# Threshold selection in a transformer block on one core: the minimum over partitions by TensorE transposes and a VectorE minimum instead of GpSimd's all-reduce

## Chip, core and metric

The kernel runs on 1 core of one Trainium2 chip. The metric is the device time of one execution in microseconds (us); lower is better. The engines are named TensorE (PE in the rows, PEld for its weight loads), VectorE (DVE), ScalarE (ACT), GpSimd (POOL) and SyncE (SP). Each engine takes its instructions in program order; between engines the order is set by semaphores that the kernel counts by hand.

## What is computed

16 images of 128 x 128 are cut into 64 patches each, embedded to 192 features, joined by a class token, and passed through one attention block (12 heads) and one feed-forward block (192 to 768 to 192). The two weight matrices of the feed-forward block are made ternary first. That is the part the change is about:

```python
def _sparse_ternary_linear(x, W, b, sparsity):
    absW = jnp.abs(W)
    scale = jnp.mean(absW)
    thresh = jnp.quantile(absW, sparsity)
    q = jnp.sign(W) * (absW > thresh).astype(W.dtype)
    return jnp.einsum('bnd,hd->bnh', x, q * scale) + b

h = _layernorm(x, ln1_g, ln1_b)
h = _sparse_ternary_linear(h, W1, b1, sparsity)
h = jax.nn.gelu(h)
h = _layernorm(h, ln2_g, ln2_b)
h = _sparse_ternary_linear(h, W2, b2, sparsity)
```

The quantile lies between two neighbouring values of the sorted magnitudes, the lower one and the next one above it, weighed by the fraction.

## The kernel before, in words

The tokens are worked in 8 tiles of 128 rows (two images each), and a small ninth tile holds the 16 class tokens (`CLS`). Attention runs as a software pipeline over the 8 tiles: in step `s` TensorE spreads the softmax of tile `s` (`spread`), projects a later tile, and contracts the output of tile `s - 2` (`combine`). VectorE weighs (`weigh`), sums (`sum_dots`), inverts (`invert_att`) and takes the output of `combine` into h1 (`take_out`, `stats_mid`, `aggr_mid`). GpSimd computes between them: `plus_one` after `sum_dots`, `attend` (the product oT, line 941) after `invert_att`, and `rstd_mid` after `aggr_mid`. `norm_mid` on VectorE then gives the normalised tile yn.

The feed-forward part of a tile starts with `turn_yn` (TensorE transposes yn), `take_yT` (ScalarE scales it and writes its first bf16 part, semaphore `y_first`), a split into two more bf16 parts (tile 0 on GpSimd: `split_y_0`, lines 953 to 956; later tiles on VectorE: `split_y`), then `hidden` (36 matmuls of 128 columns) and `contract` on TensorE.

Beside the attention the quantile is found: 31 rounds of bisection by counting with TensorE, which give the lower value `s_lo` per matrix, in every partition. Then, in step s = 6 (`TILES - 2`) of VectorE's program, `smallest_above(0)` and `smallest_above(1)` (line 1328) give for each of the 128 partitions and each matrix the smallest magnitude above `s_lo`: `sel[:, 0, :]`, 128 x 2. The minimum over the partitions must then be in every partition. Before, VectorE negates it (`negate_next`, line 1334) and GpSimd takes the maximum over all partitions (`partition_all_reduce`, line 1034), which stands in GpSimd's program behind `attend(5)` and ahead of `split_y_0`. The result goes to VectorE's `choose_next` (line 1352), and by `take_chosen`, `weigh_chosen`, `threshold`, `negative_threshold` to the four ternary operations of the first matrix (`negatives_1` and `ternary_1`, two halves each, lines 1382 and 1388), which `hidden(0)` needs. `ternary_2` (lines 1392, 1394) makes the second matrix ternary, behind `invert_att(6)` in VectorE's order.

The order on each engine is written out by hand. On VectorE around the change: `smallest_above(1)`, `take_out(4)`, `negate_next`, `stats_mid(4)`, `compare_counts`, `row_max(7)`, `aggr_mid(4)`, `choose_low`, `weigh(6)`, `norm_mid(0)`, `soft_scale(7)`, `choose_next`, ..., the ternary operations, `sum_dots(6)`, `norm_mid(1)`, `invert_att(6)`, `ternary_2`, `weigh(7)`, `split_y(1)`. On TensorE in step 7: `combine(5)`, `turn_yn(0)`, `spread(7)`, `hidden(0)`, `turn_yn(1)`, `combine(6)`, `hidden(1)`. On GpSimd: `attend(5)`, the all-reduce, `split_y_0`, `rstd_mid(4)`, `plus_one(6)`, `attend(6)`.

## Time and profile before

| | |
|---|---|
| median of 3 runs | 202.11 us (202.07 to 205.03) |
| the profiled execution | 204.15 us, of which 202.4 is the span from the first to the last instruction |
| mean granted TensorE clock | 0.882 of full speed |
| TensorE (PE) busy | 160.6 us, 79% of the span |
| VectorE (DVE) busy | 147.4 us, 73% |
| ScalarE (ACT) busy | 97.4 us, 48% |
| GpSimd (POOL) busy | 70.7 us, 35% |

No engine is busy all the time; the stages have different limits. The chain of work that ended last gives 45% of the span to TensorE, 28% to VectorE, 11% to "issue", which is time in which an engine waited for nothing that the profile shows, 6% to GpSimd and 5% to transfers. Times in the rows below count from the first instruction; "start us, us" is the start of an instruction and its duration. Neighbouring instructions of one engine overlap a little, since the end of one and the start of the next are pipelined.

### The profile page before, as it was taken

What the parts mean: (1) busy time and instruction counts of PE and PEld (TensorE: products, weight loads), DVE (VectorE), ACT (ScalarE), POOL (GpSimd) and SP (SyncE); (2) the same over time, 40 slices, a digit from 0 to 9 for tenths busy, and PEclk for the clock granted to TensorE, in tenths of its full rate; (3) what the DMA queues carried; (4) which work ended last, traced back from release to release, by engine and by line L of the source; (5) the groups of instructions that cost most, each with busy time, mean ns of one, the idle gap of its engine ahead of it and who ended that gap; (6) DMA issues with size and microseconds to landing.
All of it is one profiled execution on the core that took longest, in us unless ns stands there. A gap on an engine that the chain in (4) does not pass through costs nothing.

```text
span 202.4 us, 4413 instructions
## 1 busy us (share of the span) xinstructions
PE 160.6 (79%) x1613; PEld 146.1 (72%) x1613; DVE 147.4 (73%) x452; ACT 97.4 (48%) x241; POOL 70.7 (35%) x154
## 2 busy tenths in 40 slices
PE   0847999986378969999999997651569899999980
PEld 0747999865268859988787887641569799997980
DVE  1444556686687997499999899987396578888561
ACT  2065645744765275568677614060069025574330
POOL 0011335466920013042323244300855255343652
PEclk9999999998555675599999997899589999999996
DMA  5799900000000000000000000000000000010001
GB/s 194 306 388 306 321 3 0 5 0 0 3 1 0 5 0 2 3 0 0 3 2 3 2 3 0 0 3 2 0 0 3 0 0 22 20 23 19 22 23 42
DMA packets 4392, 8.75 MB, mean 43 GB/s; under 512 B 1073, under 2 KB 2385, under 8 KB 4370
## 3 DMA queue, kind: packets, MB, share of 16 engines
q1 hardware_dynamic: 3506, 6.63, 10.3%
q10 hardware_dynamic: 864, 1.84, 2.5%
q8 instruction: 13, 0.21, 0.5%
q14 instruction: 9, 0.07, 0.1%
HBM read 7.66 MB, written 0.80 MB: 42 GB/s over the span
## 4 chain that ended last, share of the span: by engine, by line
PE 45%; DVE 28%; issue 11%; POOL 6%; DMA 5%; ACT 2%; ACTq 0%; DVEq 0%; POOLq 0%
PE ps_w L457 5%; DMA w2f_sb<-in_w_t 5%; PE ps_b L575 4%; PE ps_t L593 4%; PE ps_o L593 4%; PE ps_c L403 4%; PE ps_w L575 3%; PE ps_b L428 3%; PE ps_l L428 3%; PE ps_o L505 3%; DVE wp L1253 3%; PE ps_b L490 3%; DVE cmask L1138 2%; DVE cmask L1136 2%; DVE ds L1266 2%
## 5 line engine op out<-in xcount | busy, mean ns | idle before, releaser
L457 PE MATMUL ps_w<-hT_all,wqkv_sb 96*128 96x128 f32 (+1 forms) x192 | 32.8, 324 | 0.0
L457 PEld LDWEIGHTS ps_w<-hT_all,wqkv_sb 96*128 96x128 f32 x192 | 28.4, 226 | 0.8 <-issue 0.3
L403 PEld LDWEIGHTS ps_c<-twos_bf,cmask 128*128 128x128 bf16 x359 | 13.2, 101 | 18.2 <-DVE cmask L1138 11.4
L403 PE MATMUL ps_c<-twos_bf,cmask 128*128 128x1 bf16 x359 | 14.2, 166 | 13.7 <-DVE cmask L1138 8.6
L505 PE MATMUL ps_o<-wout_sb,oT 128*128 128x192 f32 x96 | 21.5, 365 | 1.0 <-DVE h L1281 1.0
L716 ACT ACTIVATE signs<-hi,cand 128x896 bf16<-128x896 uint16 x15 | 15.6, 1043 | 7.8 <-DVE cand L1126 7.3
L490 PE MATMUL ps_b<-pi,ri_sb 128*128 128x132 f32 x96 | 18.1, 333 | 1.5 <-DVE pi L1242 1.5
L716 ACT ACTIVATE signs<-lo,cand 128x896 bf16<-128x896 uint16 x16 | 16.6, 1036 | 5.2 <-DVE cand L1126 4.3
L1120 DVE TENSOR_SCALAR rise<-ps_c,qs 128x2 f32<-128x2 f32 x31 | 6.6, 214 | 17.0 <-PE ps_c L413 16.5
L505 PEld LDWEIGHTS ps_o<-wout_sb,oT 128*128 128x128 f32 x96 | 17.1, 209 | 1.1 <-issue 1.1
L490 PEld LDWEIGHTS ps_b<-pi,ri_sb 128*128 128x128 f32 x96 | 15.8, 233 | 1.8 <-DVE pi L1242 1.7
L928 POOL TENSOR_TENSOR att<-ds,inv_sum 128x12 f32<-128x12 f32 x8 | 1.7, 210 | 43.5 <-DVE ds L1266 43.5
L575 PE MATMUL ps_w<-y_parts,w1q 96*128 96x128 bf16 (+3 forms) x144 | 10.9, 243 | 6.4 <-POOL y_parts L956 6.4
L575 PEld LDWEIGHTS ps_w<-y_parts,w1q 96*128 96x128 bf16 (+1 forms) x144 | 10.3, 109 | 6.6 <-issue 6.6
L428 PE MATMUL ps_o<-tokw_sb,x_sb 128*128 128x192 f32 x36 | 9.4, 418 | 5.7 <-DMA x_sb<-in_x_t 5.7
L941 POOL TENSOR_TENSOR oT<-wp,att 128x768 f32<-128x768 f32 x8 | 12.2, 1530 | 3.8 <-DVE att L1273 3.8
L792 ACT ACTIVATE yT<-ps_l,gb_s 96x128 f32<-96x128 f32 x8 | 3.2, 448 | 21.1 <-PE ps_l L548 21.1
L899 POOL TENSOR_SCALAR rs<-mv 128x1 f32<-128x1 f32 (+1 forms) x9 | 3.6, 403 | 26.8 <-DVE mv L1172 26.8
L428 PEld LDWEIGHTS ps_o<-tokw_sb,x_sb 128*128 128x128 f32 x36 | 8.2, 254 | 5.7 <-issue 5.7
L1435 DVE TENSOR_REDUCE gsum<-glsq 128x128 f32<-128x768 f32 (+1 forms) x8 | 11.8, 1475 | 0.0
L722 ACT CAST part<-ps_c 128x2 f16<-128x2 f32 x32 | 5.1, 161 | 13.7 <-PE ps_c L403 13.4
L593 PE MATMUL ps_t<-w2g,gl 128*128 128x193 f32 x60 | 11.0, 332 | 0.0
(201 smaller groups left out, 415.2 us busy)
## 6 DMA issues: line engine op xcount, KB each, us to landing
x_sb<-in_x_t SPq DMA_DIRECT2D x8, 384.0 KB, 13.3
out<-fin SPq DMA_DIRECT2D x16, 48.0 KB, 2.0
tokw_sb<-in_tok_w ACTq DMA_DIRECT2D x1, 576.0 KB, 4.7
w1f_sb<-in_w_flat SPq DMA_DIRECT2D x1, 576.0 KB, 8.3
w2f_sb<-in_w_t ACTq DMA_DIRECT2D x1, 576.0 KB, 9.4
wqkv_sb<-in_w_qkv SPq DMA_DIRECT2D x1, 576.0 KB, 13.9
wout_sb<-in_w_out SPq DMA_DIRECT2D x1, 576.0 KB, 16.3
w1t_sb<-in_w_t SPq DMA_DIRECT2D x1, 576.0 KB, 16.3
```

What stands on the lines that cost most here:

```text
L403: last = nc.tensor.matmul(cnt_part[:, m:m + 1], cmask[:, m, k * P:(k + 1) * P], twos_bf[:, both:both + 1], start=(k == 0), stop=(k == chun ...
L428: last = nc.tensor.matmul(dst, x_sb[:, t, k, :], tokw_sb[:, k, :], start=(k == 0), stop=(k == C - 1))
L457: last = nc.tensor.matmul(ps_w[:, c // 3, (c % 3) * n:(c % 3 + 1) * n], wqkv_sb[:, k, c * P:(c + 1) * P], hT_all[:, k, at:at + n], start=( ...
L490: last = nc.tensor.matmul(ps_b[:, c // 3, (c % 3) * 2 * (SEQ + 1):(c % 3 + 1) * 2 * (SEQ + 1)], hrows_sb[:, c, :], pi[:, :, :].rearrange(" ...
L505: last = nc.tensor.matmul(ps_o[:, 0:D], oT[:, t % 2, c, :], wout_sb[:, c, :], start=(c == 0), stop=(c == C - 1))
L575: last = nc.tensor.matmul(hidden_bank(t)[:, c // 3, (c % 3) * n:(c % 3 + 1) * n], w1q[0:rows, k, c * P:(c + 1) * P], y_parts[0:rows, t % 2 ...
L593: nc.tensor.matmul(dst[0:n, 0:D + 1], gl[:, ht % 2, c, at:at + n], w2g[:, c, :], start=(c == 0), stop=(c == C - 1))
L716: nc.scalar.activation(signs[:], keys[:, 1, ONES_COLS:], ACT.Sign, bias=cand[:, 1:2], scale=-1.0, accum_out=part[:, 1:2])
L941: nc.gpsimd.tensor_tensor(dst, src[:, :, 0:PATCHES], att[:, 2, :].unsqueeze(2).to_broadcast([P, 12, PATCHES]), ALU.mult)\
L1120: nc.vector.tensor_scalar(rise[:], cnt_all, col(8), step(r), ALU.is_le, ALU.mult)\
L1253: nc.vector.tensor_tensor(wp[:, t % 2], w_s[:, t % 2], spread_view()[:, :, :, 0:SEQ], ALU.mult)\
L1435: nc.vector.tensor_reduce(gsum[:, t % 2, 0:n], glsq[:, t % 2, :, 0:n].rearrange("p c n -> p n c"), AX.X, ALU.add).then_inc(gsum_ready, 1)
```

## The change

The negation and the all-reduce go. TensorE transposes, for each of the two matrices, the column of 128 minima, read as 128 equal columns (a broadcast with stride 0), so that every partition of a PSUM bank (`ps_t`, free at this time) holds all 128 minima (`spread_next`). VectorE then takes the minimum along the row, 2 x 128 elements (`least_next`), straight into `sel[:, 2, :]`. Since nothing is negated any more, `choose_low` computes 1 - x in place of x - 1. The counts of the semaphores move with it.

```diff
--- before.py
+++ after.py
@@ -531,6 +531,14 @@
                                             start=(c == 0), stop=(c == C - 1))
                 last.then_inc(rows_done, 1)
 
+            def spread_next():
+
+                pe.wait_ge(next_ready, 2)
+                for m in range(2):
+                    last = nc.tensor.transpose(ps_t[:, m * P:(m + 1) * P],
+                                               sel[:, 0, m:m + 1].to_broadcast([P, P]), ident)
+                last.then_inc(next_all, 1)
+
             def turn_yn(t):
 
                 pe.wait_ge(yn_ready, t + 1)
@@ -650,6 +658,7 @@
                 if s >= 2:
                     combine(s - 2, range(0, early))
                 if not ahead:
+                    spread_next()
                     turn_yn(0)
                 at = C - 1 if s == 1 else 1
                 spread(s, range(0, at))
@@ -1028,11 +1037,6 @@
                     rstd_mid(t - 2)
                 plus_one(t)
                 attend(t)
-                if t == LAST_ROUNDS:
-
-                    pool.wait_ge(next_ready, 1)
-                    nc.gpsimd.partition_all_reduce(sel[:, 2, :], sel[:, 1, :], P, bass.bass_isa.ReduceOp.max)\
-                        .then_inc(next_all, 1)
             rstd_mid(TILES - 2)
             rstd_mid(TILES - 1)
             rstd_mid(CLS)
@@ -1327,11 +1331,7 @@
                 dve.wait_ge(mask_ready, ROUNDS + 1)
                 nc.vector.tensor_tensor_reduce(out=wide[:, m, :], in0=cmask[:, m, :], in1=absw[:, m, :],
                                                scale=1.0, scalar=BIG, op0=ALU.add, op1=ALU.min,
-                                               accum_out=sel[:, 0, m:m + 1]).then_inc(select_step, 1)
-
-            def negate_next():
-                dve.wait_ge(select_step, 6)
-                nc.vector.tensor_scalar(sel[:, 1, :], sel[:, 0, :], -1.0, None, ALU.mult).then_inc(next_ready, 1)
+                                               accum_out=sel[:, 0, m:m + 1]).then_inc(next_ready, 1)
 
 
             def compare_counts():
@@ -1341,30 +1341,35 @@
                     .then_inc(select_step, 1)
 
             def choose_low():
-                dve.wait_ge(select_step, 7)
+                dve.wait_ge(select_step, 5)
                 nc.vector.tensor_tensor(sel[:, 4, :], sel[:, 3, :], s_lo, ALU.mult).then_inc(select_step, 1)
-                nc.vector.tensor_scalar(sel[:, 5, :], sel[:, 3, :], 1.0, None, ALU.subtract).then_inc(select_step, 1)
+                nc.vector.tensor_scalar(sel[:, 5, :], sel[:, 3, :], -1.0, 1.0, ALU.mult, ALU.add).then_inc(select_step, 1)
                 nc.vector.tensor_scalar(sel[:, 8, :], s_lo, col(6), None, ALU.mult).then_inc(select_step, 1)
 
+            def least_next():
+
+                dve.wait_ge(next_all, 1)
+                nc.vector.tensor_reduce(sel[:, 2, :], ps_t[:, 0:2 * P].rearrange("p (m k) -> p m k", m=2),
+                                        AX.X, ALU.min).then_inc(select_step, 1)
+
             def choose_next():
-                dve.wait_ge(next_all, 1)
                 dve.wait_ge(select_step, 9)
                 nc.vector.tensor_tensor(sel[:, 6, :], sel[:, 5, :], sel[:, 2, :], ALU.mult).then_inc(select_step, 1)
 
             def take_chosen():
+                dve.wait_ge(select_step, 10)
+                nc.vector.tensor_tensor(sel[:, 7, :], sel[:, 4, :], sel[:, 6, :], ALU.add).then_inc(select_step, 1)
+
+            def weigh_chosen():
                 dve.wait_ge(select_step, 11)
-                nc.vector.tensor_tensor(sel[:, 7, :], sel[:, 4, :], sel[:, 6, :], ALU.add).then_inc(select_step, 1)
-
-            def weigh_chosen():
+                nc.vector.tensor_scalar(sel[:, 9, :], sel[:, 7, :], col(3), None, ALU.mult).then_inc(select_step, 1)
+
+            def threshold():
                 dve.wait_ge(select_step, 12)
-                nc.vector.tensor_scalar(sel[:, 9, :], sel[:, 7, :], col(3), None, ALU.mult).then_inc(select_step, 1)
-
-            def threshold():
+                nc.vector.tensor_tensor(sel[:, 10, :], sel[:, 8, :], sel[:, 9, :], ALU.add).then_inc(select_step, 1)
+
+            def negative_threshold():
                 dve.wait_ge(select_step, 13)
-                nc.vector.tensor_tensor(sel[:, 10, :], sel[:, 8, :], sel[:, 9, :], ALU.add).then_inc(select_step, 1)
-
-            def negative_threshold():
-                dve.wait_ge(select_step, 14)
                 nc.vector.tensor_scalar(sel[:, 11, :], sel[:, 10, :], -1.0, None, ALU.mult).then_inc(select_step, 1)
 
             def above(m, n=P):
@@ -1377,7 +1382,7 @@
             def negatives_1(half):
                 if half == 0:
                     dve.wait_ge(ffn_in, 16 * N_FFN)
-                    dve.wait_ge(select_step, 15)
+                    dve.wait_ge(select_step, 14)
                 cols = hid_half(half)
                 nc.vector.tensor_scalar(w1neg[:, :, cols], w1t_sb[:, :, cols], below(0, HALF), None, ALU.is_lt)\
                     .then_inc(tern_step, 1)
@@ -1569,7 +1574,6 @@
             place_norms(s + 1)
             smallest_above(1)
             take_out(s - 2)
-            negate_next()
             stats_mid(s - 2)
             compare_counts()
             row_max(s + 1)
@@ -1578,6 +1582,7 @@
             weigh(s)
             norm_mid(0)
             soft_scale(s + 1)
+            least_next()
             choose_next()
             take_out(s - 1)
             take_chosen()
```

On GpSimd, the rows from the product oT of tile 5 to the split of tile 0 (yT, y_parts, y_rest), before:

```order
L941 TENSOR_TENSOR oT<-wp,att 128x768 [waits out_done,wp_ready,att_ready]
L944 TENSOR_TENSOR ocls<-wp,att 128x6x2
L1034 ISA
L1034 ISA sel<-sel 128x2 [waits next_ready]
L953 ISA
L953 TENSOR_TENSOR y_parts<-yT,y_parts 96x2x128 [waits y_first]
L954 TENSOR_TENSOR y_rest<-yT,y_parts 96x256
```

and of the changed kernel:

```order
L950 TENSOR_TENSOR oT<-wp,att 128x768 [waits out_done,wp_ready,att_ready]
L953 TENSOR_TENSOR ocls<-wp,att 128x6x2
L962 TENSOR_TENSOR y_parts<-yT,y_parts 96x2x128 [waits y_first]
L963 TENSOR_TENSOR y_rest<-yT,y_parts 96x256
L965 TENSOR_TENSOR y_parts<-y_rest,y_parts 96x2x128 [waits y0_step]
```

The three ISA rows are gone: the all-reduce and the two rows without operands, one ahead of it and one behind it on the split's line.

On TensorE, step 7 of the changed kernel from `combine(5)` (ps_o) to `hidden(0)` (ps_w):

```order
L505 MATMUL ps_o<-wout_sb,oT 128x192 [waits h1_ready,oT_ready]
L505 MATMUL ps_o<-wout_sb,oT 128x192 x5
L538 MATMUL ps_t<-ri_sb,sel 128x128 [waits next_ready]
L538 MATMUL ps_t<-ri_sb,sel 128x128
L556 MATMUL ps_c<-ri_sb,yn 96x128 [waits gb_ready,yn_ready]
L556 MATMUL ps_c<-ri_sb,yn 96x128
L490 MATMUL ps_b<-pi,ri_sb 128x132 [waits inv_sum_ready,pi_ready]
L490 MATMUL ps_b<-pi,ri_sb 128x132 x5
L583 MATMUL ps_w<-y_parts,w1q 128x128 [waits tern_step,b1_in_w1q,w_copied,y0_step,y_first]
```

The two rows of line 538 are new; the others stand as before.

On VectorE, the changed kernel from `weigh(6)` to `take_chosen`:

```order
L1257 TENSOR_TENSOR wp<-w_s,ps_b 128x780 [waits ocls_ready,w_copied,spread_done]
L1259 TENSOR_TENSOR wwp<-wsq,ps_b 128x780
L1263 COPY inv_sum<-ps_b 128x12 [waits att_step]
L1420 TENSOR_SCALAR yn<-h,mv,rs 128x192 [waits rs1_step]
L1237 RECIPROCAL rsm<-sm 128x2 [waits exp_done]
L1352 TENSOR_REDUCE sel<-ps_t 128x2 [waits next_all]
L1357 TENSOR_TENSOR sel<-sel 128x2 [waits select_step]
L1285 TENSOR_TENSOR h<-ps_o,h 128x192 [waits bias_in_h0,out_done]
L1361 TENSOR_TENSOR sel<-sel 128x2 [waits select_step]
```

Line 1352 is new; the wait for `next_all`, which `choose_next` had, is now on it. The negation stood further up, behind `take_out(4)`, and is gone.

## Rows read from the trace of the kernel before

**Rows 1.** Chain that ended last: start us, us, what.

```profile
135.77 5.87 issue
141.64 0.66 POOL y_parts L953
...
145.15 0.23 DVE att L1273
...
151.64 2.20 PE ps_b L575 x36
```

**Rows 2.** Instructions in time order, GpSimd, 126 to 154 us; in brackets idle before, releaser.

```profile
126.79 1.50 POOL L941 TENSOR_TENSOR oT<-wp,att 128x768 f32<-128x768 f32 x1 [0.51 <-DVE att L1273]
...
134.03 0.37 POOL L1034 PARTITION_ALL_REDUCE sel<-sel  x1 [5.57 <-issue]
...
143.01 0.66 POOL L956 TENSOR_TENSOR y_parts<-y_rest,y_parts 96x256 bf16<-96x256 f32 x1
...
144.62 0.21 POOL L928 TENSOR_TENSOR att<-ds,inv_sum 128x12 f32<-128x12 f32 x1
...
145.46 1.91 POOL L941 TENSOR_TENSOR oT<-wp,att 128x768 f32<-128x768 f32 x1 [0.35 <-DVE att L1273]
...
153.65 0.21 POOL L928 TENSOR_TENSOR att<-ds,inv_sum 128x12 f32<-128x12 f32 x1 [4.08 <-DVE ds L1266]
```

**Rows 3.** Lines 1034 and 953, pool configurations: count, ns min/median/max, first and last start.

```profile
L1034 POOLq MODIFY_POOL_CONFIG  x2: 4/4/4, 128.4 to 128.5; - x2
...
L953 POOLq MODIFY_POOL_CONFIG  x2: 82/82/83, 134.4 to 134.4; - x2
```

**Rows 4.** Instructions in time order, VectorE, 126 to 149 us.

```profile
126.83 1.49 DVE L1402 TENSOR_SCALAR gb_s<-ln2gb_sb,w_scale 128x12 f32<-128x12 f32 x1
...
131.02 0.28 DVE L1228 TENSOR_REDUCE nmx<-ps_l 128x2 f32<-128x130 f32 x1
...
134.44 0.16 DVE L1352 TENSOR_TENSOR sel<-sel 128x2 f32<-128x2 f32 x1 [0.60 <-POOL sel L1034]
...
135.90 0.62 DVE L1382 TENSOR_SCALAR w1neg<-w1t_sb,sel 96x768 bf16<-96x768 f32 x1
...
138.13 1.02 DVE L1388 SCALAR_TENSOR_TENSOR w1q<-w1t_sb,sel,w1neg 96x768 bf16<-96x768 f32 x1
139.07 0.96 DVE L1266 TENSOR_REDUCE ds<-wwp 128x12 f32<-128x780 f32 x1
...
145.29 0.75 DVE L1392 TENSOR_SCALAR w_work<-w2f_sb,sel 128x1152 f32<-128x1152 f32 x1
146.08 2.51 DVE L1394 SCALAR_TENSOR_TENSOR w_work<-w2f_sb,sel,w_work 128x1152 f32<-128x1152 f32 x1
```

**Rows 5.** Instructions in time order, TensorE, 130 to 148 us.

```profile
130.74 2.19 PE L505 MATMUL ps_o<-wout_sb,oT 128*128 128x192 f32 x12 [0.99 <-DVE h L1281]
133.81 0.42 PE L548 MATMUL ps_c<-ri_sb,yn 128*96 128x128 f32 x2 [0.89 <-DVE yn L1415]
135.72 1.62 PE L490 MATMUL ps_b<-pi,ri_sb 128*128 128x132 f32 x12 [1.49 <-DVE pi L1242]
143.77 4.00 PE L575 MATMUL ps_w<-y_parts,w1q 96*128 96x128 bf16 x36 [6.43 <-POOL y_parts L956]
```

**Rows 6.** Stretches: length, busy us (instructions) by engine, granted clock, DMA share, GB/s.

```profile
74.00:86.00 12.00, 11.87 (x105) 11.30 (x106) 7.84 (x28) 6.59 (x20) 2.33 (x4) 0.50 0.01 2
...
137.40:141.00 3.60, 0.00 (x0) 0.00 (x0) 2.88 (x5) 0.00 (x0) 0.00 (x0) 1.00 0.00 0
141.00:143.70 2.70, 0.00 (x0) 0.00 (x0) 0.00 (x0) 0.00 (x0) 1.95 (x3) 0.53 0.00 0
143.70:147.60 3.90, 3.83 (x37) 3.86 (x38) 2.42 (x3) 0.00 (x0) 3.32 (x6) 0.50 0.00 0
151.60:194.40 42.80, 42.20 (x427) 39.55 (x427) 31.13 (x66) 21.70 (x39) 19.44 (x53) 1.00 0.06 14
```

**Rows 7.** Line 1153, VectorE: ns min/median/max, start, form.

```profile
L1153 DVE SCALAR_TENSOR_TENSOR wide<-w_work,hi_top,w1f_sb x1: 1419/1419/1419, 66.1 to 66.1; 128x1152 f32<-128x1152 f32 x1
```

More of the change, by code:

```diff
@@ L1354, in take_chosen @@
             def take_chosen():
-                dve.wait_ge(select_step, 11)
+                dve.wait_ge(select_step, 10)
                 nc.vector.tensor_tensor(sel[:, 7, :], sel[:, 4, :], sel[:, 6, :], ALU.add).then_inc(select_step, 1)
             def weigh_chosen():
-                dve.wait_ge(select_step, 12)
+                dve.wait_ge(select_step, 11)
                 nc.vector.tensor_scalar(sel[:, 9, :], sel[:, 7, :], col(3), None, ALU.mult).then_inc(select_step, 1)
             def threshold():
-                dve.wait_ge(select_step, 13)
+                dve.wait_ge(select_step, 12)
                 nc.vector.tensor_tensor(sel[:, 10, :], sel[:, 8, :], sel[:, 9, :], ALU.add).then_inc(select_step, 1)
             def negative_threshold():
-                dve.wait_ge(select_step, 14)
+                dve.wait_ge(select_step, 13)
                 nc.vector.tensor_scalar(sel[:, 11, :], sel[:, 10, :], -1.0, None, ALU.mult).then_inc(select_step, 1)
```

## The prediction

> **What bounds the kernel now.** I read four views in this order: the chain of work that ended last, the instructions in order of time on GpSimd, VectorE and TensorE around the selection, the source lines of the two GpSimd instructions beside the removed one, and TensorE's granted clock by stretch. The engines take turns in setting the pace, so busy shares decide nothing; the stretch from 130 to 152 us does.
>
> In the chain the longest piece of that stretch is 5.87 us of nothing from 135.77 [rows 1]. Ahead of it ScalarE writes the first part of yT of tile 0, behind it GpSimd starts `split_y_0` at 141.64. GpSimd's own rows tell why: ahead of the all-reduce it sat idle for 5.57 us, and the operation itself took 0.37 (to 134.40); the split came 7.24 later, although its input was there at 135.77 [rows 1, 2]. Both gaps end in "issue", not on another engine, and in each a pool configuration stands: at 128.4 on the all-reduce's line, where GpSimd had just gone idle, and at 134.4 on the split's line, the moment the all-reduce was done [rows 3]. So GpSimd swaps its program for the all-reduce and back. That it is not slow merely after a long rest shows at 153.65: 4.08 idle, and the releaser is VectorE's `sum_dots` [rows 2]. The Trainium skill's "GPSIMD Engine Reference", section "2.1 Instruction dispatch", says that the first call to a freshly loaded kernel pays a code load of about 6 us which no instruction in the profile shows; the two gaps here are of that size.
>
> What waits on the late split: GpSimd is in order, so `rstd_mid(4)`, then `plus_one(6)` at 144.62 [rows 2], then VectorE's `invert_att(6)`, which starts at 145.15 though VectorE had finished `sum_dots(6)` at 140.03 [rows 1, 4]. From there VectorE is at work without a rest until `split_y(1)`, and TensorE's `hidden(1)` starts at 151.64 [rows 1]. From 151.6 to 194.4 TensorE is busy 42.20 of 42.80 us at clock 1.00 [rows 6]: whatever `invert_att(6)` gains passes to the end. `hidden(0)` also waits for the split, until 143.77 [rows 5], but it is off that path: VectorE's work up to 151.5 hides it.
>
> **The change, part by part.**
>
> *Two transposes on TensorE.* They stand behind `combine(5)` and ahead of `turn_yn(0)`; behind their wait are queued `turn_yn(0)`, `spread(7)` and `hidden(0)`. `combine(5)` started when VectorE had done `take_out(4)`, which stands behind `smallest_above(1)`, and ends at 130.74 + 2.19 = 132.93, so the wait is already met. The nearest row is a pair of transposes with 96 columns, 0.42; with 128 columns I take 0.5. They end at 133.4, and `turn_yn(0)` waits for VectorE's `norm_mid(0)` until 133.81 [rows 5]. Cost nothing; cover 0.4 us. Without the cover `turn_yn(0)`, `take_yT(0)` and all behind it would shift by what is over.
>
> *The minimum on VectorE.* 2 x 128 elements from PSUM. A reduction of 130 took 0.28, one of 780 took 0.96 [rows 4]: 0.28 + 126 x 0.68/650 = 0.41. It starts where VectorE stood idle for 0.60 ahead of `choose_next` (133.84 to 134.44 [rows 4]). So `choose_next` comes at 134.25, 0.2 earlier than before. Even at 0.96, the far bound, it would be only 0.36 later. The negation that goes has 2 elements per partition, like `choose_next` with its 0.16 [rows 4]; the changed signs of `choose_low` keep the number of operations. Both cost nothing.
>
> *GpSimd loses the all-reduce and both swaps.* With nothing in between, the split starts at y_first, 135.77 + 0.08. Its three operations took 143.67 - 141.64 = 2.03, so it could end at 137.9, and `rstd_mid(4)` (what lies between 143.67 and 144.62) at 138.85. Then `plus_one(6)` waits for `sum_dots(6)`, which VectorE ends at 140.03 - 0.2 = 139.83. From `plus_one` to `invert_att` it took 145.15 - 144.62 = 0.53, with 0.08 to start: 140.44 in place of 145.15. **Undisturbed gain: 4.7 us.**
>
> *What the earlier split meets.* This is the term that the rows don't show at its place. Before, the split ran while VectorE was idle; now it falls on the four ternary operations (two of 0.62, two of 1.02, from 135.90 to 139.15 [rows 4]). The rows show that such pairs exclude each other. VectorE's `gb_s`, 12 elements, took 1.49 at 126.83 and ended at 128.32, just behind the oT product of GpSimd (126.79 to 128.29) [rows 2, 4]. And `ternary_2` took 2.51 at 146.08 under oT, where the same operation over 1152 columns at line 1153 took 1.42 [rows 4, 7]. There GpSimd held on for 1.29 after VectorE's issue and VectorE lost 1.09, so 0.2 overlap. In the other direction oT, issued under an operation that ended at 146.04, ended at 147.37: 1.33 later, against a normal 1.50, so 0.17 overlap [rows 2, 4]. They take turns, so each of the three split operations (0.66) gets in between two ternary ones. Price for VectorE: 0.66 - 0.2 - 0.17 = 0.3 each, about 1.0 together. Bounds: nothing, if they do not exclude one another, and 3 x 0.66 = 2.0 if nothing overlaps. If instead GpSimd were held back until the last ternary operation (138.95), it would be through with split and `rstd_mid(4)` at 141.9, and the gain would be 2.7: the same lower bound. I take 1.0, since both handovers are measured on operations of this kind.
>
> Sum: 4.7 - 1.0 = **3.7 us**, with 2.7 and 4.7 as bounds. Against the profiled execution: span 202.4 to 198.7, its whole time 204.15 to about 200.4. The median of the runs shown, 202.11, is that of executions without the profiler, and to it I apply the same difference: **198.4 us**.
>
> **A rule that speaks against the change.** The removed operation itself is short, 0.37 on GpSimd, and what replaces it is 0.41 on VectorE and 0.5 on TensorE. The Trainium skill's "VectorE: DVE Perf Modes", section "Rules for kernel authors", sends a reduction along the partition axis to GpSimd. By the rule the time would not fall, by the rows it falls, since the idle time on either side is 12.8 us and the operation 0.37.
>
> **The rivals.**
> - *No meeting on the SBUF side.* 4.7 gained: 197.4. For it: GpSimd's split has small tiles. Against it: the two rows above. Chance 0.14.
> - *TensorE's clock falls at a worse place.* Before, TensorE rested from 137.3 [rows 5]; the granted clock was still 1.00 up to 141.0, then 0.53, and 0.50 under `hidden(0)` [rows 6], where it was hidden. Now `hidden(0)` starts near 139.1, so the rest is half as long, but two of some 2 us follow, around `combine(6)`. If the clock is low when `hidden(1)` starts, that costs the difference between `hidden(0)` at 0.50 (3.8 of busy time between 143.7 and 147.6 [rows 6]) and `hidden(1)` at 1.00 (2.2 [rows 1]), 1.6: 200.0. Chance 0.14.
> - *The gap stays, or only the operations' own time counts.* If GpSimd's start at 141.64 were not due to the swap, or if the replaced and the replacing operations were all there is (0.41 against a wait of 0.60 on VectorE), nothing moves: 202.1. That is where the Trainium skill's rule named above would put it. Against it: the built order of GpSimd has no swap left between `attend(5)` and the split. Chance 0.04.
> - *Slower: the clock stays low from `hidden(1)` on.* In the stretch from 74 to 86 us TensorE was busy 11.87 of 12 us and the clock still stood at 0.50 [rows 6]. A low stretch loses 1.6 of 3.8, or 0.42 of itself; 12 us of it would cost 5.1: 203.5. It decides from 3.7/0.42 = 8.8 us on, and makes the kernel slower by 2% (4.0 us) from 18 us on. Against it: before, the clock came back during `hidden(0)` and `combine(6)`. Chance 0.06, half of it beyond 2%.
>
> **How the numbers follow.** The forecast, meetings at 0 to 2 us with 1.0 as the likeliest, has 0.62: 198.4, its own range 197.7 to 199.5. The range reaches down to the case without meetings, 0.2 lower for a better fit of the pieces, and up to the clock's price with the same margin: 197.2 to 200.2. That leaves out the last two rivals and a part of the second. 2% (4.0 us, 198.1), about what a measurement of this kernel can tell from no change, lies inside the forecast: three tenths of it (0.19) and the case without meetings (0.14) are faster, 0.33. Slower 0.03, the rest, 0.64, within.
>
> **What the changed profile would show.** GpSimd: no pool configuration between `attend(5)` and the split, and the split starts near 135.85, waiting on ScalarE instead of "issue". If it is later by several us, the main step is wrong. VectorE: the minimum near 133.8 at about 0.4, no wait ahead of it; the four ternary operations together about 1 us longer, with the second and third split operations also drawn out; `invert_att(6)` near 141.4 with little idle time ahead. TensorE: transposes done by 133.5, `turn_yn(0)` still at 133.8; `hidden(0)` near 139.1, `hidden(1)` near 147.9; the stretch from `hidden(1)` to the last `contract` again 42.8 long at 1.00. A later `turn_yn(0)`, ternary operations drawn out by over 2 us, or a clock below 1.00 behind `hidden(1)` would each break the sum, and the first place where the times leave these says which.

## The result

| | before | after |
|---|---|---|
| median of 20 executions each | 203.69 us (202.07 to 205.46) | 201.93 us (199.93 to 203.56) |
| profiled execution, its span | 204.15, 202.4 | 201.58, 199.5 |
| mean granted TensorE clock | 0.882 | 0.895 |
| busy: TensorE, VectorE, ScalarE, GpSimd | 160.6, 147.4, 97.4, 70.7 | 159.9, 148.6, 97.3, 71.6 |

The ratio after to before is 0.9934, with a 95% interval of 0.9905 to 0.9962: 0.8 to 1.9 us faster, which is less than 2%. (The ratio, and the comparisons of spans below, leave out executions more than 1.5% above the fastest of their kernel; the medians do not.) The forecast of 198.4 is 3.5 too low, and 201.93 lies above the range of 197.2 to 200.2; a change within 2% had the largest chance, 0.64. Part of that is the base: 202.11 was the median of three executions, twenty gave 203.69. The larger part is the gain: 1.3 by the ratio and 1.8 by the medians, where 3.7 was forecast.

The changed kernel's GpSimd in order of time (columns as in [rows 2]):

```profile
135.01 0.95 POOL L962 TENSOR_TENSOR y_parts<-yT,y_parts 96x256 bf16<-96x256 f32 x1 [7.38 <-ACT y_parts L804]
135.92 1.38 POOL L963 TENSOR_TENSOR y_rest<-yT,y_parts 96x256 f32<-96x256 f32 x1
137.37 0.86 POOL L965 TENSOR_TENSOR y_parts<-y_rest,y_parts 96x256 bf16<-96x256 f32 x1
...
140.00 0.28 POOL L937 TENSOR_TENSOR att<-ds,inv_sum 128x12 f32<-128x12 f32 x1 [0.25 <-DVE ds L1270]
```

Both gaps of [rows 2] are gone. GpSimd still rests for 7.38 us ahead of the split, but now ScalarE ends the wait, at the moment it has written its part. The three operations of the split, 2.03 long before, now take 3.22 (135.01 to 138.23), and `plus_one(6)` waits for VectorE's `sum_dots(6)`, as forecast.

VectorE of the changed kernel in order of time:

```profile
132.91 0.40 DVE L1352 TENSOR_REDUCE sel<-ps_t 128x2 f32<-128x256 f32 x1
133.34 0.16 DVE L1357 TENSOR_TENSOR sel<-sel 128x2 f32<-128x2 f32 x1
...
134.81 0.61 DVE L1387 TENSOR_SCALAR w1neg<-w1t_sb,sel 96x768 bf16<-96x768 f32 x1
135.46 1.31 DVE L1393 SCALAR_TENSOR_TENSOR w1q<-w1t_sb,sel,w1neg 96x768 bf16<-96x768 f32 x1
136.69 1.02 DVE L1387 TENSOR_SCALAR w1neg<-w1t_sb,sel 96x768 bf16<-96x768 f32 x1
137.75 1.30 DVE L1393 SCALAR_TENSOR_TENSOR w1q<-w1t_sb,sel,w1neg 96x768 bf16<-96x768 f32 x1
138.97 0.95 DVE L1270 TENSOR_REDUCE ds<-wwp 128x12 f32<-128x780 f32 x1
...
140.61 0.23 DVE L1277 RECIPROCAL att<-att 128x12 f32<-128x12 f32 x1 [0.39 <-POOL att L939]
```

The minimum took 0.40 and waited for nothing. The ternary operations, 0.62, 1.01, 0.61, 1.02 before [rows 4], are now 0.61, 1.31, 1.02, 1.30, and `invert_att(6)` hardly waits. TensorE and its clock tell what the forecast did not have:

```profile
129.90 2.19 PE L505 MATMUL ps_o<-wout_sb,oT 128*128 128x192 f32 x12 [0.99 <-DVE h L1285]
131.92 0.38 PE L538 MATMUL ps_t<-ri_sb,sel 128*128 128x128 f32 x2
132.97 0.42 PE L556 MATMUL ps_c<-ri_sb,yn 128*96 128x128 f32 x2 [0.67 <-DVE yn L1420]
...
138.34 2.20 PE L583 MATMUL ps_w<-y_parts,w1q 96*128 96x128 bf16 x36 [2.08 <-POOL y_parts L965]
...
142.88 3.27 PE L505 MATMUL ps_o<-wout_sb,oT 128*128 128x192 f32 x12 [2.13 <-POOL oT L950]
147.10 3.88 PE L583 MATMUL ps_b<-y_parts,w1q 96*128 96x128 bf16 x36 [0.95 <-DVE y_parts L1432]
```

The same kernel by stretches (columns as in [rows 6]):

```profile
141.00:142.50 1.50, 0.00 (x0) 0.00 (x0) 1.47 (x2) 1.45 (x4) 1.50 (x1) 1.00 0.00 0
142.50:144.00 1.50, 1.12 (x6) 1.12 (x7) 1.50 (x2) 1.49 (x2) 1.50 (x2) 0.96 0.00 0
144.00:145.50 1.50, 1.50 (x6) 1.50 (x6) 1.50 (x3) 1.47 (x4) 0.86 (x3) 0.50 0.00 0
...
148.50:150.00 1.50, 1.50 (x17) 1.50 (x15) 0.76 (x2) 0.00 (x0) 0.46 (x3) 0.50 0.00 0
150.00:151.00 1.00, 1.00 (x13) 1.00 (x11) 0.00 (x0) 0.00 (x0) 1.00 (x1) 0.64 0.06 16
151.00:194.00 43.00, 42.24 (x404) 39.48 (x402) 30.93 (x65) 18.92 (x32) 19.34 (x57) 1.00 0.07 15
```

Before, `hidden(0)` ran at half clock (4.00 for 36 matmuls [rows 5]), where it was hidden, and `hidden(1)` took 2.20 [rows 1]. Now `hidden(0)` takes 2.20, TensorE rests for 2.13 ahead of `combine(6)`, and from 144 on, while `combine(6)` runs, the granted clock is 0.50, which is 1.2 of 2.4 GHz. It is still low under `hidden(1)`, which everything after it waits for and which takes 3.88.

### The profile page after: what moved, and what is told of

It is laid out like the page before. It is cut to its first block, busy times and chain, and to the rows that moved or that the text cites. A ratio compares the mean times of both kernels' runs of the same rounds, so it can differ in the third digit from the quotient of the medians.

```text
span 199.5 us, 4411 instructions
## 1 busy us (share of the span) xinstructions
PE 159.9 (80%) x1615; PEld 145.2 (73%) x1615; DVE 148.6 (74%) x452; ACT 97.3 (49%) x241; POOL 71.6 (36%) x153
## 3 DMA queue, kind: packets, MB, share of 16 engines
q10 hardware_dynamic: 864, 1.84, 2.4%
## 4 chain that ended last, share of the span: by engine, by line
PE 46%; DVE 32%; issue 9%; POOL 6%; DMA 4%; ACT 2%; ACTq 0%; DVEq 0%; POOLq 0%
PE ps_w L457 5%; PE ps_b L583 5%; PE ps_t L601 4%; PE ps_o L601 4%; DMA q_sb<-in_sparsity 4%; PE ps_c L403 4%; PE ps_o L505 4%; PE ps_b L490 3%; PE ps_w L583 3%; PE ps_b L428 3%; DVE wp L1257 3%; DVE cmask L1142 2%; DVE cmask L1140 2%; DVE ds L1270 2%; DVE cand L1130 2%
## 5 line engine op out<-in xcount | busy, mean ns | idle before, releaser
L505 PE MATMUL ps_o<-wout_sb,oT 128*128 128x192 f32 x96 | 22.5, 377 | 3.1 <-POOL oT L950 2.1
L505 PEld LDWEIGHTS ps_o<-wout_sb,oT 128*128 128x128 f32 x96 | 17.7, 214 | 3.5 <-POOL oT L950 2.4
L490 PE MATMUL ps_b<-pi,ri_sb 128*128 128x132 f32 x96 | 18.6, 342 | 1.2 <-DVE pi L1246 1.2
L490 PEld LDWEIGHTS ps_b<-pi,ri_sb 128*128 128x128 f32 x96 | 16.4, 242 | 1.6 <-DVE pi L1246 1.5
L428 PE MATMUL ps_o<-tokw_sb,x_sb 128*128 128x192 f32 x36 | 8.9, 401 | 5.5 <-DMA tokw_sb<-in_tok_w 5.5
L428 PEld LDWEIGHTS ps_o<-tokw_sb,x_sb 128*128 128x128 f32 x36 | 7.6, 237 | 5.5 <-issue 5.5
L583 PE MATMUL ps_b<-y_parts,w1q 96*128 96x128 bf16 (+1 forms) x144 | 10.5, 240 | 1.0 <-DVE y_parts L1432 1.0
L583 PEld LDWEIGHTS ps_b<-y_parts,w1q 96*128 96x128 bf16 (+1 forms) x144 | 10.0, 110 | 1.5 <-issue 1.4
L583 PE MATMUL ps_w<-y_parts,w1q 96*128 96x128 bf16 (+3 forms) x144 | 9.1, 221 | 2.1 <-POOL y_parts L965 2.1
```

Of the source, the lines that this page charges most:

```text
L428: last = nc.tensor.matmul(dst, x_sb[:, t, k, :], tokw_sb[:, k, :], start=(k == 0), stop=(k == C - 1))
L490: last = nc.tensor.matmul(ps_b[:, c // 3, (c % 3) * 2 * (SEQ + 1):(c % 3 + 1) * 2 * (SEQ + 1)], hrows_sb[:, c, :], pi[:, :, :].rearrange(" ...
L505: last = nc.tensor.matmul(ps_o[:, 0:D], oT[:, t % 2, c, :], wout_sb[:, c, :], start=(c == 0), stop=(c == C - 1))
L583: last = nc.tensor.matmul(hidden_bank(t)[:, c // 3, (c % 3) * n:(c % 3 + 1) * n], w1q[0:rows, k, c * P:(c + 1) * P], y_parts[0:rows, t % 2 ...
```

## Where the gain went: one clock for all traces

The stretch up to the selection takes a different time in each execution, whatever the kernel: `smallest_above(1)` ended between 127.5 and 131.1 in the traces of this case. So the table counts from that end (in the changed kernel's trace 129.48), in us, worked out from the rows of each trace. "Last" is the end of TensorE's last operation.

| kernel | ternary end | `invert_att(6)` | `hidden(1)` starts | it takes | last |
|---|---|---|---|---|---|
| before | 8.84 | 14.84 | 21.33 | 2.20 | 66.35 |
| after | 9.57 | 11.13 | 17.62 | 3.88 | 64.32 |
| after, second trace (e2_after) | 11.28 | 12.83 | 19.32 | 2.20 | 64.33 |
| after, third trace (e13_after_2) | 10.56 | 12.12 | 18.61 | 2.20 | 63.63 |
| after, fourth trace (e14_after_3) | 9.57 | 11.13 | 17.62 | 2.20 | 62.64 |
| e1_busy | 11.27 | 12.84 | 19.33 | 2.20 | 64.36 |
| e3_swap_here | 8.58 | 14.59 | 21.09 | 2.20 | 66.10 |
| e4_swap_early | 9.56 | 11.13 | 17.61 | 3.91 | 64.34 |
| e5_thin_split | 8.58 | 10.14 | 16.63 | 3.15 | 63.29 |
| e6_before_busy | 9.06 | 15.47 | 21.96 | 2.20 | 66.99 |
| e9_turn_first | 9.58 | 11.14 | 17.63 | 2.20 | 62.64 |
| e10_first_busy | 9.58 | 11.14 | 17.63 | 2.20 | 62.65 |
| e12_first_busy_2 | 9.57 | 11.13 | 17.62 | 2.20 | 62.64 |
| e11_sum_first | 10.31 | 10.71 | 17.20 | 2.20 | 62.23 |

In the trace of after and in e14_after_3, `invert_att(6)` comes 14.84 - 11.13 = 3.71 earlier than before, and so does `hidden(1)`. That is the forecast's 3.7. (Before has a single trace here; e3 and e6, whose GpSimd swaps stand at the same place, end at 66.10 and 66.99, so the 66.35 of before is good to some 0.6.) The theory tested below: the swap was worth 4.7 and the meetings took 1.0 back, as forecast; then TensorE's clock takes up to 1.7 of the rest, at one of two places. The rival: the meetings (GpSimd's split and VectorE's ternary operations holding each other up), or the transposes as such, cost more than the sum allowed.

## The experiments

**The changed kernel again, three times.** No edit; e2_after has twelve executions, the other two one each.

> The changed kernel as it is, on the same chip as the others. Theory 1: the ratio to before is 0.990 to 0.996; in this execution hidden(1) takes either some 3.9 us, with a granted clock near 0.5, or 2.2 with 1.00, and the span differs by that. Theory 2: hidden(1) and the clock under it say nothing of the span.

Measured: ratio 0.9925 (0.9882 to 0.9968), again a small gain. Its trace lost as much as the first, but at another place: the span does not go with `hidden(1)` alone, as had been expected. TensorE of e2_after in order of time:

```profile
120.44 2.20 PE L505 MATMUL ps_o<-wout_sb,oT 128*128 128x192 f32 x12
...
122.95 1.15 PE L490 MATMUL ps_b<-pi,ri_sb 128*128 128x132 f32 x8
126.31 1.08 PE L475 MATMUL ps_l<-wsq,invm 128*32 128x65 f32 x24 [2.22 <-DVE invm L1224]
127.95 4.18 PE L505 MATMUL ps_o<-wout_sb,oT 128*128 128x192 f32 x12 [0.56 <-DVE h L1285]
131.92 0.63 PE L538 MATMUL ps_t<-ri_sb,sel 128*128 128x128 f32 x2
...
146.85 2.20 PE L583 MATMUL ps_b<-y_parts,w1q 96*128 96x128 bf16 x36 [0.55 <-issue]
```

And VectorE's minimum in the same trace:

```profile
132.59 0.42 DVE L1352 TENSOR_REDUCE sel<-ps_t 128x2 f32<-128x256 f32 x1 [1.55 <-PE ps_t L538]
```

Here TensorE rested for 2.22 between `spread(6)` (line 490) and the softmax logits of tile 7 (line 475, at 126.31), and the granted clock was 0.50 under `combine(5)`: 4.18 in place of 2.19. The two transposes stand behind it, so the minimum waits 1.55, and the ternary operations end 1.7 later than in the first trace. Then `hidden(1)` runs at full clock, and the sum is the same, 64.33 against 64.32.

> The changed kernel, a further execution with its trace; expected as for the one before it.

The one before it is e13_after_2:

> The changed kernel, one more execution with its trace. Theory: the last operation of TensorE comes 62.65 us after the end of smallest_above(1) (neither combine(5) nor hidden(1) on a low clock), 64.3 (one of them) or 66.0 (both), and nothing in between; time around the span 2.05 to 2.2.

The fourth trace is the forecast's undisturbed case: the granted clock was 0.50 from 141 to almost 148, under `combine(6)`, and nothing waited for it. TensorE of e14_after_3 in order of time:

```profile
139.20 2.41 PE L583 MATMUL ps_w<-y_parts,w1q 96*128 96x128 bf16 x36 [2.09 <-POOL y_parts L965]
141.41 0.63 PE L556 MATMUL ps_l<-ri_sb,yn 128*96 128x128 f32 x2
143.75 4.21 PE L505 MATMUL ps_o<-wout_sb,oT 128*128 128x192 f32 x12 [1.70 <-POOL oT L950]
147.96 2.20 PE L583 MATMUL ps_b<-y_parts,w1q 96*128 96x128 bf16 x36
```

`combine(6)` took 4.21 and ended just when `hidden(1)` could start, at 17.62 on the common count: last 62.64, 3.71 ahead of before. The third trace lies between, with `combine(5)` at 3.57 and the minimum waiting 0.94 (last 63.63). So it is not all or nothing, as had been expected of these two: a clock that comes back in the middle of `combine(5)` gives a part. Against the one trace of before the gain of the four is 2.03, 2.02, 2.72 and 3.71, 2.6 in the mean.

**Keeping TensorE busy.** Matmuls on constants into a free bank (`keep_busy`, its definition left out here), ahead of `hidden(0)`, `combine(6)` and `hidden(1)`; the first of them wait for the minimum, so as not to overwrite its bank:

```diff
+            pe.wait_ge(select_step, 9)
+            keep_busy(26)
             hidden(0)
             turn_yn(1)
+            keep_busy(26)
             combine(TILES - 2, range(C))
+            keep_busy(28)
             hidden(1)
```

> The changed kernel with matmuls of no use on TensorE (bf16, 128 columns, into ps_t, which nobody reads until beta_row): 26 ahead of hidden(0), 26 ahead of combine(6), 28 ahead of hidden(1), where it rested for about 2 us each. Theory 1 (the low clock under combine(6) and hidden(1) takes back 1.7 of the 3.7 us): clock 1.00 from 127 on, hidden(1) 2.2 us in place of 3.88, combine(6) 2.1 in place of 3.27, hidden(1) starts 3.7 earlier than before relative to smallest_above(1) as in the changed kernel, ratio to before 0.984 to 0.988. Theory 2 (the loss is not the clock: the executions of the changed kernel are longer somewhere else): ratio stays at 0.993 or gets worse by what the added matmuls push back.

Measured: 0.9903 (0.9863 to 0.9944), between the two theories: 0.984 to 0.988 had been expected of the first. In its trace (of the longest of its twelve executions, but with the same loss at the same place as e2_after) `hidden(1)` does take 2.20, as expected, but `combine(5)`, ahead of the filler, took 4.18 and the minimum waited 1.55: last 64.36. The filler removes the one place and leaves the other. With the second trace this is why the transposes themselves were tried next.

**The transposes ahead of `combine(5)`.** `spread_next` moves up, so that the minimum no longer waits for `combine(5)`. e9 is this alone, e10 and e12 (one kernel, run twice) have the filler of e1 too.

e9's edit:

```diff
+                if not ahead:
+                    spread_next()
                 if s >= 2:
                     combine(s - 2, range(0, early))
                 if not ahead:
-                    spread_next()
                     turn_yn(0)
```

> The changed kernel with the two transposes ahead of combine(5) instead of behind it. Theory (in executions in which combine(5) falls on a low clock, 4.2 us in place of 2.2, the transposes behind it come 1.7 us too late and the minimum waits for them): the minimum has no wait on TensorE in any execution, and from the end of smallest_above(1) to the first ternary operation there are 5.3 to 5.5 us, where the changed kernel has 5.3 with combine(5) at 2.2 and 7.0 with combine(5) at 4.2; combine(5) starts at most 0.4 later; ratio to before 0.985 to 0.991. Rival (the transposes ahead hold up combine(5) and turn_yn(0) by as much): ratio 0.992 or more.

> The transposes ahead of combine(5) and the added matmuls ahead of hidden(0), combine(6) and hidden(1), both. Theory (the low clock takes back the gain at two places, under combine(5) and under hidden(1), in some executions at the one, in others at the other): hidden(1) 2.2, no wait of the minimum, ratio 0.981 to 0.987, that is the 3.7 us of the forecast. Rival: if only one of the places matters, the ratio is that of the better of the two single edits.

> The kernel with transposes ahead of combine(5) and the added matmuls again. Theory (from the end of smallest_above(1) on it is 3.7 us shorter than before in every execution; that its first six executions gained only 2.2 on the mean lies in the stretch ahead of that, which no edit touches and whose length differs by execution): the last operation of TensorE 62.6 to 62.7 after smallest_above(1), spans spread over 3 us or more like those of before, ratio 0.981 to 0.988. Rival (the added matmuls or the order cost something that the stretch behind smallest_above(1) does not show): spans again within 1 us, ratio 0.989 or more.

In the traces both losses are gone. In e10 `combine(5)` took 2.87, partly at low clock, without a wait at the minimum, and all three end at 62.64 or 62.65. The times followed only in part: e9 0.996 (0.9916 to 1.0005), e10 0.9896 (0.9859 to 0.9932), e12 0.9834 (0.9778 to 0.9889). For e10 and e9 that misses what was expected; e12 lies where it was expected, with spans spread over 2.3 us in place of 3 or more. e10 and e12 are one kernel, so the difference between them shows how much six executions leave to the stretch ahead of the selection: in e10's trace `smallest_above(1)` ended at 131.0, the second latest of the fourteen. Their mean spans are 2.3 and 3.7 shorter than those of before on the same chip, 3.0 between them, against 1.7 for e2_after. That points the way the theory says. For e9, whose traced execution lost nothing and whose spans are only 1.5 shorter, I have no explanation that a trace shows; without the filler the clock may be low under `hidden(1)` in its other executions, which is not shown.

**The swap put back, with nothing depending on it.** An all-reduce of a constant, at its old place (e3) or where GpSimd has long nothing to do, ahead of the attention (e4, the same call ahead of the loop over the tiles). e3's edit, without the line that makes `spare`:

```diff
                 attend(t)
+                if t == LAST_ROUNDS:
+                    nc.gpsimd.partition_all_reduce(spare[:], neg_half[:], P, bass.bass_isa.ReduceOp.max)
```

> The changed kernel, with an all-reduce over one column of constants that nobody reads put back into GpSimd's program between attend(5) and the split of tile 0, without any wait on VectorE. Theory 1 (the two program swaps are what was removed): pool configurations return on both lines, the split starts at about 127.6 + 5.6 + 0.4 + 7.2 = 140.8 (from the span's start, 135.0 without it), hidden(0) some 5.8 us later, and the whole gain goes: ratio 0.998 to 1.005. Rival (the gain came from the shorter way of the minimum to choose_next, or from the all-reduce no longer waiting for VectorE): the split starts within 1 us of 135, ratio as for the changed kernel.

> The same all-reduce that nobody reads, but put at GpSimd's long rest ahead of plus_one(0) (about 57 to 74 us). Theory 1 (a swap costs only what waits behind it): about 13 us of swaps and operation lie in a rest of 17 us, plus_one(0) starts as before, ratio within 0.003 of the changed kernel. Rival (GpSimd is slower after a swap, or the loading disturbs the other engines): ratio 0.998 or more.

GpSimd of e3_swap_here in order of time:

```profile
134.64 0.38 POOL L1042 PARTITION_ALL_REDUCE spare<-neg_half  x1 [5.78 <-issue]
141.79 0.66 POOL L963 TENSOR_TENSOR y_parts<-yT,y_parts 96x256 bf16<-96x256 f32 x1 [6.77 <-issue]
```

No engine waits for this all-reduce's result, and still both gaps are back (5.78 and 6.77), `invert_att(6)` is at 14.59 as before, and the time is that of before: 1.004 (0.9992 to 1.0087). The whole gain on the path is the swap; transposes and minimum in place of the all-reduce's value are worth nothing of it. e4, by contrast, is faster than before, 0.9893 (0.9851 to 0.9936), and its path is that of after to 0.02 us. Within 0.003 of the changed kernel had been expected; e2_after on the same chip has 0.9925, which is 0.0032 or 0.6 us off, 0.25 of them by the time around the span (below). GpSimd of e4_swap_early in order of time:

```profile
61.93 0.38 POOL L1034 PARTITION_ALL_REDUCE spare<-neg_half  x1 [5.79 <-issue]
73.77 0.21 POOL L938 TENSOR_TENSOR att<-ds,inv_sum 128x12 f32<-128x12 f32 x1 [11.46 <-DVE ds L1272]
```

In the same trace, of the source line of that second operation (columns as in [rows 3]):

```profile
L938 POOLq MODIFY_POOL_CONFIG  x2: 83/83/83, 62.3 to 62.3; - x2
```

The way back begins at 62.3, as soon as the all-reduce is done, and the first ordinary operation at 73.77 waits for VectorE, not for "issue": the rest of 17.6 us, from 56.14 to 73.77, hides the swap whole. The Trainium skill's "GPSIMD Engine Reference", section "2.1 Instruction dispatch", gives about 6 us for the first call of a freshly loaded kernel; the gaps into the all-reduce agree, 5.57 to 5.80 here. The way back, where an operation was waiting for it, took 6.77 to 7.64.

**Fewer columns in the split.** To see what its meeting with the ternary operations costs, GpSimd splits 4 of the 128 columns per half; tile 0 then goes on with less exact parts. The first of the three operations; the others change alike, and a memset at the start sets the other columns to zero:

```diff
-                nc.gpsimd.tensor_tensor(second, yT[:, 0, :, 0:P], first, ALU.subtract).then_inc(y0_step, 1)
+                nc.gpsimd.tensor_tensor(second, yT[:, 0, :, 0:4], first, ALU.subtract).then_inc(y0_step, 1)
```

> The changed kernel, with the split of tile 0 on GpSimd done for 4 of 128 columns only (the other columns of the second and third part are zeros set at the start, so tile 0 is computed from less exact parts). Theory (split and ternary operations exclude each other; 1.0 us of VectorE): the four ternary operations take 0.62, 1.02, 0.61 and 1.02 again in place of 0.61, 1.31, 1.02 and 1.30, sum_dots(6) ends some 1.0 earlier after smallest_above(1) than in the changed kernel, invert_att(6) 0.8 to 1.0 earlier; ratio lower than the changed kernel's by up to 0.005. Rival (the ternary operations are slow for another reason, such as TensorE or ScalarE reading at the same time): they stay at 1.3, 1.0 and 1.3.

VectorE of e5_thin_split in order of time:

```profile
136.01 0.62 DVE L1388 TENSOR_SCALAR w1neg<-w1t_sb,sel 96x768 bf16<-96x768 f32 x1
136.66 1.01 DVE L1394 SCALAR_TENSOR_TENSOR w1q<-w1t_sb,sel,w1neg 96x768 bf16<-96x768 f32 x1
137.60 0.61 DVE L1388 TENSOR_SCALAR w1neg<-w1t_sb,sel 96x768 bf16<-96x768 f32 x1
138.25 1.01 DVE L1394 SCALAR_TENSOR_TENSOR w1q<-w1t_sb,sel,w1neg 96x768 bf16<-96x768 f32 x1
...
140.82 0.23 DVE L1278 RECIPROCAL att<-att 128x12 f32<-128x12 f32 x1 [0.39 <-POOL att L939]
```

All four are back at their durations of [rows 4], and `invert_att(6)` comes at 10.14, 0.99 earlier than in after: the meetings cost 1.0, the rival of a dearer meeting falls. The ratio of 0.9895 (0.9845 to 0.9944) is from four executions, and its trace loses 1.6 again, more than the 0.99 won, to the clock, which was low from the middle of `hidden(1)` (3.15) to beyond its end: last 63.29, where 62.64 - 0.99 = 61.65 would have been the case without such a loss. The Trainium skill's "GPSIMD Engine Reference", section "8. Key points", has GpSimd share its SBUF interfaces with VectorE where a VectorE instruction has two SBUF inputs or a 2-port mode. The rows agree for `ternary_1`, which has two tensor inputs (1.01 to 1.30). `negatives_1`, with one, was held up too (0.61 to 1.02); in which mode it ran no run here shows.

**The kernel before, with its clock held up.** 92 fillers ahead of `hidden(0)`, to see whether the low clock there was free:

```diff
+            keep_busy(92)
             hidden(0)
             turn_yn(1)
```

> The kernel before with 92 matmuls of no use on TensorE ahead of hidden(0), in the rest from 137.3 to 143.8. Theory (the low clock under hidden(0) was hidden there by VectorE's work): hidden(0) takes 2.2 in place of 4.0 at clock 1.00, hidden(1) starts as before, ratio 0.998 to 1.002. Rival (TensorE's clock sets the pace there too): ratio 0.99 or less.

TensorE of e6_before_busy in order of time:

```profile
143.01 2.20 PE L580 MATMUL ps_w<-y_parts,w1q 96*128 96x128 bf16 x36 [1.69 <-issue]
```

Here `hidden(0)` took 2.20, as expected, and `hidden(1)` came no sooner for it (21.96 in the table), so the low clock under `hidden(0)` was indeed hidden. But the kernel was slower, 1.0079 (1.004 to 1.0117), where 0.998 to 1.002 had been expected. GpSimd of the same trace:

```profile
132.87 0.37 POOL L1040 PARTITION_ALL_REDUCE sel<-sel  x1 [5.80 <-issue]
140.88 0.66 POOL L959 TENSOR_TENSOR y_parts<-yT,y_parts 96x256 bf16<-96x256 f32 x1 [7.64 <-issue]
```

Both swaps were longer than in before (5.57 and 7.24), and `invert_att(6)` is 0.63 later by them. One trace does not tell whether the filler lengthens a swap or whether it varies by this much; nor do 0.6 us explain the whole of 1.6.

**All of it together, and one step more.** e10's kernel, with the swap of e4 kept in its rest (for the time around the span, below), and with `sum_dots(6)` and `norm_mid(1)` ahead of the ternary operations on VectorE, so that less stands between the split and `invert_att(6)`:

```diff
+            sum_dots(s)
+            norm_mid(1)
             negatives_1(0)
             ternary_1(0)
             negatives_1(1)
             ternary_1(1)
-            sum_dots(s)
-            norm_mid(1)
             invert_att(s)
```

> Transposes ahead of combine(5), the added matmuls at three places, an all-reduce that nobody reads in GpSimd's long rest (57 to 74 us), and on VectorE sum_dots(6) and norm_mid(1) ahead of the ternary operations instead of behind them. Theory: sum_dots reads one tensor and does not exclude the split, so the split runs under it and two of three meetings go: invert_att(6) 10.3 to 10.6 us after the end of smallest_above(1) in place of 11.13, hidden(1) 16.8 to 17.1 in place of 17.63, the last operation of TensorE 61.9 to 62.1 in place of 62.65; time around the span 1.8 in place of 2.1; ratio to before 0.978 to 0.984. Rival (the meetings only move to other pairs): invert_att(6) stays at 11.1 or later, ratio 0.985 or more.

Measured: 200.04 us (median of 6), 0.979 (0.9738 to 0.9842). It beats both kernels. VectorE of e11_sum_first in order of time:

```profile
134.46 0.93 DVE L1282 TENSOR_REDUCE ds<-wwp 128x12 f32<-128x780 f32 x1
...
135.60 1.02 DVE L1399 TENSOR_SCALAR w1neg<-w1t_sb,sel 96x768 bf16<-96x768 f32 x1
136.66 1.31 DVE L1405 SCALAR_TENSOR_TENSOR w1q<-w1t_sb,sel,w1neg 96x768 bf16<-96x768 f32 x1
137.89 0.60 DVE L1399 TENSOR_SCALAR w1neg<-w1t_sb,sel 96x768 bf16<-96x768 f32 x1
138.53 1.01 DVE L1405 SCALAR_TENSOR_TENSOR w1q<-w1t_sb,sel,w1neg 96x768 bf16<-96x768 f32 x1
139.94 0.23 DVE L1289 RECIPROCAL att<-att 128x12 f32<-128x12 f32 x1 [0.39 <-POOL att L950]
```

The split now begins beside `sum_dots(6)`, which loses nothing (0.93), and draws out two ternary operations in place of three. The reason given for it, that `sum_dots` reads one tensor, is not shown: `negatives_1` reads one too and was drawn out (1.02). `invert_att(6)` is at 10.71, and the last operation ends at 62.23, 0.4 sooner than in e10; both are some 0.1 later than expected.

## The prediction, step by step

- **The swap goes (undisturbed gain 4.7): right.** The split starts when ScalarE has written its part, waits for ScalarE and not for "issue", and e3 shows that this is the whole gain on the path. The Trainium skill's "VectorE: DVE Perf Modes", section "Rules for kernel authors", sends a reduction along the partition axis to GpSimd; here the kernel without that is 0.8 to 1.9 us faster, and e4 shows that GpSimd's price is not the operation but the place of its swap.
- **The meetings (1.0, bounds 0 and 2.0): right.** They cost 0.98 in the rows of after and 0.99 by e5.
- **The minimum (0.41, no wait): right in size, 0.40.** In the changed kernel without a wait only where `combine(5)` ran at full clock.
- **"Two transposes ... Cost nothing; cover 0.4 us": failed.** The cover was counted from `combine(5)` at 2.19. At the low clock `combine(5)` takes up to 4.18, and with it the transposes behind it in TensorE's queue, the minimum and the ternary operations (start at 6.99 against 5.33 on the common count: 1.7). Before, `choose_next` waited for GpSimd, not for TensorE's queue, so that a slow `combine(5)` would have reached only `turn_yn(0)`; that is read from the order, no trace of before or of e3 and e6 has a slow `combine(5)`. The change adds this dependence; the text named the cover and what stands behind it, and did not ask what the clock does to the work in front of it.
- **The clock at `hidden(1)`: the right rival with too small a chance.** It was priced at 1.6 and measured at 3.88 - 2.20 = 1.68. It got 0.14. In the four traces of the changed kernel one has it, two have the loss at `combine(5)`, one has neither. The argument "before, the clock came back during `hidden(0)` and `combine(6)`" took one execution for the rule. So the sum put the clock at nothing, and the runs show 0 to 1.7 for it. In before the long rest put the low clock under `hidden(0)`, where it was free; taking the wait away moved it on.
- **"Its whole time": the time around the span was taken as fixed, and is not.** See below; 0.3.
- **The base.** 202.11 came from three executions, and the reason given for it, that they ran without the profiler, does not hold: the later executions each carry a span of their own, and those of before run from 199.3 to 203.6. It was a draw from that spread, and 1.6 of the 3.5 that the forecast is off by.

The sum as the runs show it: 3.7 on the path, less 1.1 (the mean of the clock's price over the four traces: 1.68, 1.69, 0.99, 0), less 0.3 around the span, makes 2.3; if most executions lose 1.7, it is 1.7. Measured: 1.3 by the ratio (interval 0.8 to 1.9), 1.8 by the medians. Spans of e2_after are 1.7 shorter than those of before on its chip, and those of e4, whose path is that of after, 2.1, both near 3.7 - 1.7 = 2.0. So the timed executions look as if most lost the 1.7, but that is read from the spans: in which share of executions the clock falls where stays open, as does the part of the ratio below 1.7.

## What to carry to other kernels

An operation for which GpSimd swaps its program is priced by the swaps on both sides of it, and by whether GpSimd has a rest that hides them: the same all-reduce cost nothing on the path in e4 and the whole gain in e3. Before calling a wait's removal a gain, ask where the low TensorE clock that lived in that wait goes next, and whether an operation newly put on TensorE stands behind work that may run at half speed. Put such a short operation at the head of the queue, and count times from a common event when the stretch ahead of it varies by more than the effect.

## What was not expected of the hardware

- **Time around the span.** Execution time less span was 1.79 to 1.84 us on average in every kernel with an all-reduce (before 1.83 over 35 executions, e3 1.84, e4 1.83, e6 1.80, e11 1.79) and 2.08 to 2.10 in those without (after 2.10 over 20, e1 2.08, e2 2.08, e9 2.09, e10 2.09, e12 2.10; e5, with one more GpSimd memset, 2.21). The all-reduce in e4 and e11 does no useful work and still has the lower figure. Dropping it costs 0.3 us outside the span; what happens there no trace shows.
- **One fall of the clock moves the next.** In the first and fourth trace of after, `combine(4)` ran slow (3.20 and 3.51), TensorE rested only 0.54 to 0.55 behind `spread(6)`, and `combine(5)` took 2.19. In the second and third `combine(4)` took 2.20, TensorE rested for 2.22 there, and `combine(5)` took 4.18 and 3.57. All fourteen traces go one of these two ways: ten with `combine(4)` at 3.09 to 3.51 and `combine(5)` at 2.19, four (e1 and e10 are the others) with 2.20 and then 2.87 to 4.18. What sends an execution one way or the other no trace shows. TensorE of after in order of time, as an instance of the first:

```profile
122.38 3.20 PE L505 MATMUL ps_o<-wout_sb,oT 128*128 128x192 f32 x12
...
128.26 0.65 PE L475 MATMUL ps_l<-wsq,invm 128*32 128x65 f32 x24 [0.55 <-DVE invm L1224]
```

- **A meeting costs GpSimd by the instruction, not by its size.** In e5 GpSimd's third split operation, 8 elements per partition, took 0.81 beside a ternary operation, and the second operation of `rstd_mid` (128x1) 1.33, against 0.20 for the split's second operation, of the same 8 elements, 0.66 for one at full size and 0.55 for that of `rstd_mid` where VectorE does not hold them up. GpSimd of e5_thin_split in order of time:

```profile
136.65 0.20 POOL L963 TENSOR_TENSOR y_rest<-yT,y_parts 96x8 f32<-96x8 f32 x1
136.93 0.81 POOL L965 TENSOR_TENSOR y_parts<-y_rest,y_parts 96x8 bf16<-96x8 f32 x1
...
138.34 1.33 POOL L986 TENSOR_TENSOR rs<-rs,neg_half 128x1 f32<-128x1 f32 x1
```
